# Fused attention block with depthwise convolution: x and results laid out by set, and the residual added in the output's memory

**Profiler page.** The page is one execution under the profiler, slowest core; times in us unless marked ns, Lnnn a source line. Parts: engine busy times, 40 slices in busy tenths (PEclk is TensorE's granted clock), DMA queues, the critical chain, the costliest instruction groups (busy, mean ns, idle before and its releaser), DMA issues.

```text
span 1935.1 us, 16396 instructions; the slowest of 8 cores (1899.3 to 1935.1 us)
## 1 busy us (share of the span) xinstructions
PE 1433.9 (74%) x5602; PEld 708.4 (37%) x5602; DVE 1573.6 (81%) x1143; ACT 1068.8 (55%) x2313; POOL 160.2 (8%) x177
## 2 busy tenths in 40 slices
PE   0003789898889989888999988887558586867676
PEld 0002235354444544444454444443223232322332
DVE  6775689999999999999988999996798656857750
ACT  0002567778767867776776777866455334334321
POOL 0000001000000000000000000000002111112111
PEclk9999999999999999999788999998878888878888
DMA  9996645436454543644553564347698999999998
GB/s 306 334 332 162 150 106 136 93 87 141 110 103 93 132 97 82 147 109 86 111 117 79 110 131 98 79 108 183 150 251 215 250 260 255 272 257 274 274 258 223
DMA packets 178786, 327.00 MB, mean 169 GB/s; under 512 B 10352, under 2 KB 151472, under 8 KB 167440
## 3 DMA queue, kind: packets, MB, share of 16 engines
q1 hardware_dynamic: 131904, 196.72, 36.0%
q0 software_dynamic: 30672, 104.08, 28.6%
q10 hardware_dynamic: 16128, 25.17, 4.1%
HBM read 183.32 MB, written 50.34 MB: 121 GB/s over the span
## 4 chain that ended last, share of the span: by engine, by line
PE 30%; DMA 29%; ACT 22%; DVE 9%; issue 5%; SPq 4%; ACTq 0%; POOL 0%; POOLq 0%; DVEq 0%
DMA v_rows<-conv_mem 12%; PE psum L488 9%; PE psum L511 9%; DMA result<-second_mem 7%; DVE conv_mem L1037 7%; DMA u_mem<-x_k 6%; PE psum L493 5%; ACT ao_main L732 5%; ACT u_mem L688 5%; ACT second_mem L763 5%; PE psum L541 4%; ACT qk_mem L711 3%; SPq L343 2%; ACT ao_rest L732 2%; ACT result L745 2%
## 5 line engine op out<-in xcount | busy, mean ns | idle before, releaser
L1037 DVE SCALAR_TENSOR_TENSOR conv_mem<-u_mem,taps,conv_mem 128x1024 f32<-128x1024 f32 (+1 forms) x782 | 1248.8, 1672 | 9.6 <-ACT u_mem L688 8.8
L488 PE MATMUL psum<-x_ring,w_main 128*128 128x512 f32 (+1 forms) x1104 | 440.2, 647 | 165.4 <-ACT u_mem L688 147.5
L688 ACT ACTIVATE u_mem<-psum,u_bias 128x512 f32<-128x512 f32 x382 | 241.4, 686 | 248.7 <-PE psum L493 245.8
L488 PEld LDWEIGHTS psum<-x_ring,w_main 128*128 128x128 f32 (+1 forms) x1104 | 138.7, 172 | 353.4 <-issue 158.8
L493 PE MATMUL psum<-x_ring,w_rest 64*128 64x512 f32 (+1 forms) x1104 | 246.6, 661 | 0.0
L511 PE MATMUL psum<-u_mem,pair_diag 128*128 128x512 f32 x384 | 185.7, 637 | 33.3 <-ACT qk_mem L711 33.3
L541 PE MATMUL psum<-qk_mem 128*96 128x192 f32 x1024 | 187.9, 346 | 23.0 <-ACT qk_mem L711 23.0
L763 ACT ACTIVATE second_mem<-u_mem,taps 128x1024 f32<-128x1024 f32 (+1 forms) x114 | 168.4, 1508 | 42.3 <-DMA result<-second_mem 42.3
L541 PEld LDWEIGHTS psum<-qk_mem 128*96 128x96 f32 x1024 | 174.5, 174 | 43.1 <-ACT qk_mem L711 26.9
L732 ACT ACTIVATE ao_main<-conv_mem 128x256 f32<-128x256 f32 x448 | 181.4, 426 | 0.2
L533 PEld LDWEIGHTS psum<-ident,conv_mem 128*128 128x128 f32 x1152 | 126.2, 143 | 130.4 <-issue 100.2
(11 more groups left out here) (102 smaller groups left out, 953.4 us busy)
## 6 DMA issues: line engine op xcount, KB each, us to landing
u_mem<-x_k SPq DMA_DIRECT2D x23, 2048.0 KB, 20.0
x_ring<-x_k SPq DMA_DIRECT2D x34, 1024.0 KB, 7.0
result<-second_mem POOLq DMA_DIRECT2D x34, 1024.0 KB, 7.5
x_ring<-x_v SPq DMA_DIRECT2D x18, 1024.0 KB, 13.8
x_ring<-x_k SPq DMA_DIRECT2D x68, 256.0 KB, 7.9
result<-second_mem POOLq DMA_DIRECT2D x34, 512.0 KB, 4.9
logits_mem<-second_mem POOLq DMA_DIRECT2D x32, 512.0 KB, 7.5
v_rows<-conv_mem SPq DMA_DIRECT2D x16, 1024.0 KB, 16.3
```

Source lines behind the costliest of these rows:

```text
L488: pe.matmul(to, w_main[:, col:col + width], x_ring[:, x_set % 2, s:s + 3:2, :], start=True, stop=False)
L688: ins = act.activation(rows, bank, ACT.Identity, bias=u_bias[:, i:i + 1])
L1037: dve.scalar_tensor_tensor(acc, u[m][:, (g + dy) % 4, :, dx:dx + W], taps[:, i, k:k + 1], before, ALU.mult, ALU.add).then_inc(taps_done[m], 1)
```

**Old kernel.**

| | before |
|---|---|
| median of 3 runs (lowest to highest) | 1925.45 us (1919.34 to 1928.62) |
| span of the profiled execution, slowest core | 1935.1 us |
| spans of the 8 cores | 1899.3 to 1935.1 us |
| PE, DVE, ACT busy, share of the span | 74%, 81%, 55% |
| DMA packets in all, under 2 KB | 178786, 151472 |
| DMA moved | 327.00 MB, 169 GB/s |

**Reference program.**

```python
def _L0_conv_ref(x, qkv_w, dw_w, proj_w, temperature):
    qkv = jnp.einsum('oc,bchw->bohw', qkv_w, x)                # 1x1 conv, 192 -> 576 channels
    qkv = conv_general_dilated(qkv, dw_w, (1, 1), 'SAME', feature_group_count=3 * c, ...)  # 3x3 depthwise
    q, k, v = jnp.split(qkv, 3, axis=1)
    q, k, v = (t.reshape(b, HEADS, c, -1) for t in (q, k, v))  # 8 heads; 192 rows, n = 24 * 65536 / 192
    attn = softmax(jnp.einsum('bhcn,bhdn->bhcd', l2norm(q), l2norm(k)) * temperature)
    out = jnp.einsum('bhcd,bhdn->bhcn', attn, v).reshape(b, c, h, w)
    return jnp.einsum('oc,bchw->bohw', proj_w, out)

x = x + _L0_conv_ref(_gn(x), ...)      # x: (2, 192, 256, 256) float32, _gn: group norm, 32 groups
```

**Change tried.**

`x_k`, `x_v` and the output lie in DRAM by set, with a partition's 12 (output: 6) slots of 256 floats side by side. A set is loaded by one DMA with 12 KB per partition, where three DMAs took 1 KB per row and slot. The statistics read the image itself (`x_img`), in parts of 16 rows as before. During stage 1, with every second set, SyncE's queue copies one row of the residual (128 x 6 KB, two DMAs) from `x_v` to the output in DRAM, for 15 of the 16 rows. In stage 2 one accumulating DMA on GpSimd's queue adds the half of `result` onto the output's row; it takes the place of three accumulating DMAs from `x_v` into `result` and three stores of `result`. The last row is stored plainly, as before.

```diff
             def load_set(g):
                 if g >= 2:
                     sp.wait_ge(u_ready, set_count(g - 2))
                 source, t = (x_k, g) if g < SETS1 else (x_v, g - SETS1)
-                sp.dma_start(x_ring[:, g % 2, 0:CHUNKS, :], source[0:P, :, t, :]).then_inc(x_loaded[g % 2], DMA)
-                rest = source[P:C].rearrange("c (s e) r w -> c e s r w", e=2)
-                for half in range(2):
-                    sp.dma_start(x_ring[REST * half:REST * (half + 1), g % 2, CHUNKS:, :], rest[:, half, :, t, :]).then_inc(
-                        x_loaded[g % 2], DMA)
+                sp.dma_start(x_ring[:, g % 2, :, :], source[:, t, :, :]).then_inc(x_loaded[g % 2], DMA)
...
+            def copy_input(r):
+                for to, of in ((slice(0, OWN), slice(0, OWN)), (slice(OWN, OUT_SLOTS), slice(CHUNKS, CHUNKS + OWN // 2))):
+                    sp.dma_start(out[:, r, to], x_v[:, 1 + r, of]).then_inc(input_copied, DMA)
+
             for g in range(2, SETS1 + 4):
                 load_set(g)
-
-            def store_out(r):
-                q = r % 2
-                if r < ROWS2 - 1:
-                    sp.wait_ge(input_added[q], 3 * DMA * (r // 2 + 1))
-                else:
-                    sp.wait_ge(out_evac, 3 * (r + 1))
-                sp.dma_start(out[0:P, :, r, :], result[:, q, 0:OWN, :]).then_inc(out_stored[q], DMA)
-                for half in range(2):
-                    sp.dma_start(out[P:C, half:half + 3:2, r, :],
-                                 result[REST * half:REST * (half + 1), q, OWN:, :]).then_inc(out_stored[q], DMA)
+                if g % 2 and 5 <= g < 5 + 2 * (ROWS2 - 1):
+                    copy_input((g - 5) // 2)
+
+            def store_last_out():
+                sp.wait_ge(out_evac, 3 * ROWS2)
+                sp.dma_start(out[:, ROWS2 - 1], result[:, (ROWS2 - 1) % 2]).then_inc(last_out_stored, DMA)
...
-                if r < ROWS2 - 1:
-                    for n in projected_in(r - 1):
-                        store_out(n)
-            for n in range(ROWS2 - 5, ROWS2):
-                store_out(n)
+            store_last_out()
...
-            def add_input(r):
+            def add_out(r):
 
                 pool.wait_ge(out_evac, 3 * (r + 1))
-                pool.dma_start(result[:, r % 2, 0:OWN, :], x_v[0:P, 0:OWN, 1 + r, :], accum_op=ALU.add).then_inc(input_added[r % 2], DMA)
-                for half in range(2):
-                    pool.dma_start(result[REST * half:REST * (half + 1), r % 2, OWN:, :],
-                                   x_v[P:C, half:half + 3:2, 1 + r, :], accum_op=ALU.add).then_inc(input_added[r % 2], DMA)
+                if r == 0:
+                    pool.wait_ge(input_copied, 2 * DMA * (ROWS2 - 1))
+                pool.dma_start(out[:, r], result[:, r % 2], accum_op=ALU.add).then_inc(out_stored[r % 2], DMA)
...
-    out_dram = nc.dram_tensor("out_dram", (C, OWN, ROWS2, W), F32, kind="ExternalOutput").ap()
+    out_dram = nc.dram_tensor("out_dram", (P, ROWS2, OUT_SLOTS, W), F32, kind="ExternalOutput").ap()
```

More of the change, by code:

```diff
@@ L43 @@
 GN_CHUNK = GN_ROWS * W
-PER_PARTITION = C * CHUNKS // P
-GN_PARTS = [(m, r, GN_ROWS) for m in range(PER_PARTITION) for r in range(0, ROWS1, GN_ROWS)][:-1] + [
-    (PER_PARTITION - 1, ROWS1 - 16, 8), (PER_PARTITION - 1, ROWS1 - 8, 4), (PER_PARTITION - 1, ROWS1 - 4, 4)]
+GN_PER_PARTITION = C * H // P
+GN_PARTS = [(r, GN_ROWS) for r in range(0, GN_PER_PARTITION, GN_ROWS)][:-1] + [
+    (GN_PER_PARTITION - 16, 8), (GN_PER_PARTITION - 8, 4), (GN_PER_PARTITION - 4, 4)]
+X_SLOTS, OUT_SLOTS = CHUNKS + CHUNKS // 2, OWN + OWN // 2
 GN_RING = 4
@@ L137, in fills_ahead, with conv_preact_core @@
     return len(u_schedule()[2][r]) if r == 2 else 2
-def conv_preact_core(nc, x_k, x_v, w_qkv_t, taps_in, proj_t, temperature, ident_in, group_avg_in, group_sel_in,
+def conv_preact_core(nc, x_img, x_k, x_v, w_qkv_t, taps_in, proj_t, temperature, ident_in, group_avg_in, group_sel_in,
                      edge_mask_in, out):
@@ L192, in conv_preact_core @@
         soft = sb("soft", [LQ, 4, HEADS])
-        x_ring = sb("x_ring", [P, 2, CHUNKS + CHUNKS // 2, W])
+        x_ring = sb("x_ring", [P, 2, X_SLOTS, W])
         u_mem = sb("u_mem", [P, sum(U_RING[m] * SLOTS[m] for m in STAGE1) * PAD])
@@ L201, in conv_preact_core @@
         ao_main, ao_rest = sb("ao_main", [P, OWN, W]), sb("ao_rest", [P, OWN, W])
-        result = sb("result", [P, 2, 6, W])
+        result = sb("result", [P, 2, OUT_SLOTS, W])
         second_mem = sb("second_mem", [P, 8, W])
@@ L239, in conv_preact_core @@
         gn_in = [u_mem[:, GN_CHUNK * q:GN_CHUNK * (q + 1)] for q in range(GN_RING)]
-        bn = qk_mem[:, 0:PER_PARTITION * ROWS1 * W // BN * 6].rearrange("p (k s) -> p k s", s=6)
+        bn = qk_mem[:, 0:GN_PER_PARTITION * W // BN * 6].rearrange("p (k s) -> p k s", s=6)
         k_scale = u_mem[0:LQ, u_start["q_rest"]:u_start["q_rest"] + HEADS * LK].rearrange("p (h n) -> p h n", h=HEADS)
@@ L284, in conv_preact_core @@
         proj_ready, out_evac = sem("proj_ready"), sem("out_evac")
-        input_added = [sem("input_added0"), sem("input_added1")]
+        input_copied, last_out_stored = sem("input_copied"), sem("last_out_stored")
         out_stored = [sem("out_stored0"), sem("out_stored1")]
@@ L301, in _ @@
         def _(sp):
-            x_gn = x_k.rearrange("c s r w -> (c s) r w").rearrange("(p m) r w -> p m r w", p=P)
+            x_gn = x_img.rearrange("c h w -> (c h) w").rearrange("(p r) w -> p r w", p=P)
             def gn_load(k):
-                m, r, n = GN_PARTS[k]
-                sp.dma_start(gn_in[k % GN_RING][:, 0:n * W], x_gn[:, m, 1 + r:1 + r + n, :]).then_inc(gn_loaded[k % GN_RING], DMA)
+                r, n = GN_PARTS[k]
+                sp.dma_start(gn_in[k % GN_RING][:, 0:n * W], x_gn[:, r:r + n, :]).then_inc(gn_loaded[k % GN_RING], DMA)
             def load_set(g):
@@ L401, in _ @@
                     load_v(r - 1, 1)
-                if r < ROWS2 - 1:
-                    for n in projected_in(r - 1):
-                        store_out(n)
-            for n in range(ROWS2 - 5, ROWS2):
-                store_out(n)
+            store_last_out()
             for q in range(2):
-                sp.wait_ge(out_stored[q], 3 * DMA * ROWS2 // 2)
+                sp.wait_ge(out_stored[q], DMA * ((ROWS2 - q) // 2))
+            sp.wait_ge(last_out_stored, DMA)
         @block.gpsimd
@@ L438, in _ @@
                     if n < ROWS2 - 1:
-                        add_input(n)
+                        add_out(n)
         @block.tensor
@@ L475, in first_conv @@
                             seen.add(g)
-                            pe.wait_ge(x_loaded[g % 2], 3 * DMA * (g // 2 + 1))
+                            pe.wait_ge(x_loaded[g % 2], DMA * (g // 2 + 1))
                         if f >= 2:
@@ L894, in take_out @@
                 if r >= 2:
-                    act.wait_ge(out_stored[r % 2], 3 * DMA * (r // 2))
+                    act.wait_ge(out_stored[r % 2], DMA * (r // 2))
                 else:
@@ L955, in _ @@
             at = 0
-            for k, (_, _, n) in enumerate(GN_PARTS):
+            for k, (_, n) in enumerate(GN_PARTS):
                 dve.wait_ge(gn_loaded[k % GN_RING], DMA * (k // GN_RING + 1))
@@ L1146, with by_set @@
     x = np.asarray(x)
+    def by_set(chunks):
+        rows = np.stack(chunks, axis=2)
+        rest = np.concatenate([rows[P:, :, 0::2], rows[P:, :, 1::2]])
+        return np.ascontiguousarray(np.concatenate([rows[:P], rest], axis=2))
     padded = np.zeros((BATCH, C, H + 2, W), np.float32)
@@ L1152 @@
             order = chunk_order(chunk_group)
-            x_k = np.stack([padded[b, :, ROWS1 * s:ROWS1 * s + SETS1] for s in order], axis=1)
+            x_k = by_set([padded[b, :, ROWS1 * s:ROWS1 * s + SETS1] for s in order])
             for row_group in range(ROW_GROUPS):
                 r0 = ROWS2 * row_group
-                x_v = np.stack([padded[b, :, ROWS1 * s + r0:ROWS1 * s + r0 + SETS2] for s in order], axis=1)
-                in_maps.append({"x_k": x_k, "x_v": x_v, **shared, "edge_mask_in": edge_masks(order, row_group)})
+                x_v = by_set([padded[b, :, ROWS1 * s + r0:ROWS1 * s + r0 + SETS2] for s in order])
+                in_maps.append({"x_img": x[b], "x_k": x_k, "x_v": x_v, **shared, "edge_mask_in": edge_masks(order, row_group)})
                 places.append((b, order[:OWN], r0))
@@ L1165 @@
     for (b, own, r0), result in zip(places, results):
+        got = result["out_dram"]
         for i, s in enumerate(own):
-            out[b, :, ROWS1 * s + r0:ROWS1 * s + r0 + ROWS2, :] = result["out_dram"][:, i]
+            rows = slice(ROWS1 * s + r0, ROWS1 * s + r0 + ROWS2)
+            out[b, 0:P, rows, :] = got[:, :, i]
+            out[b, P:C, rows, :] = got[REST * (i % 2):REST * (i % 2 + 1), :, OWN + i // 2]
     return out
```

**Outcome.** The kernel now needs 2.4% less time.

| | before | after |
|---|---|---|
| median | 1925.45 us | 1883.79 us |
| ratio of times, 95% interval | | 0.9756 (0.9714 to 0.9799) |
| the same kernels again, in a later set of runs | 1934.91 us | 1885.0 us, ratio 0.9751 (0.9695 to 0.9807) |
| span of the profiled execution, slowest core | 1935.1 us | 1865.2 us |
| median span of the 8 cores | 1919.8 us | 1851.9 us |

What follows compares the result with a forecast made beforehand. Statistics and stage 2 were taken as bound by DMA, stage 1 by VectorE. Gains in stage 2 of 43 us (stores), 9 us (longer rows) and 10 us (SyncE's queue) gave 1925 - 62 = 1863 us, range 1815 to 1915 us.

Steps and rivals of the forecast that it cites:

- Stores that leave stage 2: Stage 2, SyncE's queue: 15 stores of 768 KB, 11.8 MB at 273 GB/s, leave, about 43 us of all engines.
- Longer rows for the sets: Stage 2 set loads, some 17 MB in 12 KB rows, rise from 273 to 319 GB/s: 9 us more off.
- The accumulating transfer: GpSimd's queue, stage 2: same bytes in another direction, taken at its present 184 GB/s, no gain.
- The strongest way to a slower end: Adding onto DRAM costs twice the 64 us, copies delay stage 1 by 15 us: 1942 us; slower by over 0.5%: 0.07.
- SyncE's queue held back by the issue of the output's stores: Stage 2 chain: store issue delays `v_rows` stores, 52 us of the chain; only 10 us counted beside the engines' 52.
- Copies in stage 1 and the statistics: 11.8 MB copied in half idle stage 1, delay offset by shorter set loads, net nothing; statistics unchanged.
- time taken off the DMA engines is time taken off the end: Stage 2, DMA share 1.06: engine time saved counts in full, 52 us of the 62 us forecast.

**Why the prediction was right in direction and range, and what it got wrong.**

The forecast was 62 us off the time, 1863 us; measured were 47 us (ratio 0.9756, 0.9714 to 0.9799). The main cause is the one that it named: stage 2 was bound by the DMA engines, and the change took transfers out of it and made others shorter. It is measured from the first to the last store of the v0 tile (one part of the values, stored once per output row), called the stretch here; DMA time is the time that the packets of the three queues took in it on all 16 engines. The stretch was 512.7 us before, with 508.8 us of DMA time in it, and 455.8 us after, with 429.2 us (medians of the cores). With 768 KB of stores per row put back on the same queue, without a wait, 28 us of the gain were lost again by the ratio, and 42 us by the medians of all runs.

The terms were mis-sized and partly cancelled: more DMA time left than forecast, and less of it came back as time. That the total came so near is in part luck.

- Stores that leave stage 2: forecast 43 us of DMA time for 11.8 MB. With the residual's new way alone (copied in stage 1, finished rows added onto it in DRAM), in the old 1 KB rows, SyncE's queue took 34 us less in that stretch, for 8.3 MB less: 48 us for 11.8 MB at that rate. Nearly right.
- Longer rows for the sets: forecast 9 us, for 17 MB from 273 GB/s to the rate of the statistics' loads, 319 GB/s. This was the most mis-sized term. From the residual alone to the whole change, SyncE's queue moves the same 67 MB in 237.6 and 209.9 us, 28 us less, of which the sets are all that got longer rows. The rate of before was right: in stage 1 the sets ran at 271 GB/s in 1 KB rows (median of the cores, 700 to 1300 us). The rate of long rows was too low: with long rows alone (the layout by set, the residual added and the rows stored as before) they ran at 370 GB/s there. The statistics' loads read at 319 to 329 GB/s with 16 KB per row, and were no upper bound for a set. The bytes were low, too: 13 sets, 20.4 MB, are loaded in the stretch. At 271 and 370 GB/s that makes an estimate of 20 us; what the other 8 us are was not isolated. The Trainium skill, "DMA: Bandwidth & Descriptors", section Specifications, gives 512 B as the smallest transfer for line rate; the trace does not bear it out as a point beyond which length stops to matter, since from 1 KB to 12 KB rows the rate still rose from 271 to 370 GB/s, though the number of DMAs per set and the addresses changed with the length.
- The accumulating transfer: forecast unchanged at 184 GB/s. The direction is nearly free: with the residual's new way alone, GpSimd's queue took 174.3 us for 31.8 MB where it took 174.0 us for 32.6 MB, 3% more per byte. Longer rows gave 10 us (163.8 us with long rows alone), and the whole change 14. The strongest way to a slower end, an accumulation onto DRAM at twice the price, did not occur.
- SyncE's queue held back by the issue of the output's stores: forecast 10 us beside the transfers. Putting back a wait for every row's accumulating store at the old place does not test this: the kernel before waited there for only 4 to 7 us per core. It does show that the queue has slack after the change, since 50 to 66 us of waiting per core left the ratio at 0.9719 against 0.9756. The issues themselves were long: those of the output's stores and the sets' loads held the queue for 253 of 513 us before and for 6 us after. But the stretch did not follow them: long rows alone took 227 us of them off and gave 33 us, the residual alone 111 us and gave 43 us, as much as its 41 us of DMA time. So nothing speaks for a gain beside the transfers; what the issue alone cost was not isolated.
- Copies in stage 1 and the statistics: forecast no change, with a delay by the copies that the shorter set loads give back. The first store of v0 came at 1341.5 us before, at 1350.7 us with the residual alone (copies, no long rows), at 1332.2 us with long rows alone, and at 1332.0 and 1339.2 us in two executions after. That fits a price of some 9 us that the long rows pay back, as forecast. But executions with the changed kernel's stage 1 span 1332.0 to 1345.0 us, so 9 us in one execution are not clear of the scatter.

The step that failed is "time taken off the DMA engines is time taken off the end". The sum of DMA time taken off was 80 us in the stretch, not 52 us, and only 57 us of it came back. Before, the stretch had 4 us more than its DMA time; after, 27 us. The loss came mostly with the long rows, and not with the lower sum alone. The residual alone took off 41 us of DMA time and shortened the stretch by 43 us, with the engines still full (467.7 of 469.9 us). Long rows alone took off 48 us and gave 33 us, with 19 us of rest at 460.3 us; on top of the residual they took off 38 us and gave 14 us. Nor are the halves independent: long rows made the output's stores shorter, and the residual's new way took the same stores out, so the DMA time that they take off alone, 48 and 41 us, is 89 us and not 80. In time, with wide intervals, the halves gave 40 and 34 us alone, 50 together, all against 1935 us in their sets of runs. With the rows' accumulating stores left out of the changed kernel, another 33 us of DMA time went, and the stretch fell by 22 us, while the whole time fell by 39 us.

Why the engines are left idle after long rows is open. The chain of work that ended last points to a candidate: the stores of the values' rows fell from 53% to 6.5% of it, and the trip of a row through the attention product and its scratch memory, 68.7% of it, took their place. But with the residual alone the same trip made up 56% while the engines were full, so the chain does not decide. VectorE, busy 367 of 447 us in the stretch on core 0, is near as well, and TensorE's granted clock rose from 0.84 to 0.87 in the stretch. Which of these binds next was not isolated.

The remaining difference, from 57 us in the stretch to 47 us in time, is not settled: the metric is the slowest of eight cores, and the median span fell by 68 us in one pair of profiled executions (1919.8 to 1851.9) and by 54 us with the second execution after (1865.9).

**What to carry to other kernels.**

Where a stage's DMA share is near 1, price each transfer by its own queue's time and bytes, measured between two events that bracket the same work. Take the rate of long rows from a transfer of the same kind, over all cores and a long window: here 100 us on one core gave 229 GB/s for the old sets, where the eight cores' median over 600 us is 271. Move transfers to a stage with idle DMA engines and lengthen the rows, but expect a part of the sum to be lost. In this kernel transfers that left the stage paid in full (41 us of DMA time, 43 us of stretch), and longer rows two thirds or less (48 us, 33 us). Two gains that touch the same transfer do not add either. In this kernel short rows remain in the trips through `v_rows` and `a_rows`; most packets of stage 2 are still under 2 KB (35,869 of 48,956 on core 0 in the stretch).

**What the runs showed of the hardware that was not expected.**

- In a half idle stage, sets in 12 KB rows and one DMA ran at 370 GB/s of busy engine time (361 to 377 over the cores), those in 1 KB rows and three DMAs at 271 (243 to 278).
- Adding onto DRAM from SBUF took the engines nearly as long as adding onto SBUF from DRAM: 174.3 us for 31.8 MB and 174.0 us for 32.6 MB in the whole queue, of which the residual's transfers are a part.
- With the DMA engines full, issuing alone held SyncE's queue for long: 134.9 us for the 13 sets of the stretch in 1 KB rows and 39 DMAs, and 5.9 us after the change in 12 KB rows and 13 DMAs.
- 50 to 66 us of waiting per core put into SyncE's queue left the ratio at 0.9719, where the kernel without it had 0.9756.
